# Layer 3 cross-attention: 32-row fp32 score groups in place of bf16 stacks that go through DRAM

**Profile.** How to read it: one execution, slowest core, us unless ns; L and a number is a source line. 1 busy time by engine, 2 the same in 40 slices (tenths; PEclk the granted TensorE clock), 3 DMA queues, 4 the chain that set the end, 5 groups by cost and what they waited for, 6 DMA issues and landing times. The chain is left out here.

```text
span 1127.8 us, 15169 instructions
## 1 busy us (share of the span) xinstructions
PE 824.5 (73%) x5829; PEld 563.7 (50%) x5830; DVE 550.4 (49%) x1176; ACT 278.8 (25%) x443; POOL 120.7 (11%) x113
## 2 busy tenths in 40 slices
PE   4843244088999678896998999999964464788883
PEld 3531122034545367665885666666832353665553
DVE  2787889176787338444322222222287478522223
ACT  2103403013444415651111111111122220112220
POOL 3010001000000102000310000001340000150004
PEclk8965557558999979995999999999987687699997
DMA  8000008341220100006930111111225330622223
GB/s 292 4 0 1 0 9 173 108 119 55 83 66 27 36 14 1 2 3 243 409 138 12 31 38 38 32 34 40 59 76 129 100 89 3 199 89 66 75 66 107
DMA packets 69527, 86.43 MB, mean 77 GB/s; under 512 B 21025, under 2 KB 60945, under 8 KB 67729
## 3 DMA queue, kind: packets, MB, share of 16 engines
q1 hardware_dynamic: 64354, 75.31, 21.5%
q0 software_dynamic: 3072, 8.39, 2.3%
q10 hardware_dynamic: 2032, 1.77, 0.5%
HBM read 60.94 MB, written 20.58 MB: 72 GB/s over the span
## 5 line engine op out<-in xcount | busy, mean ns | idle before, releaser
L1523 PE MATMUL PS<-arena,XN 128*128 x368 | 140.6, 525 | 10.8 <-ACT XN L1595 8.9
L779 DVE TENSOR_REDUCE arena<-PS 128x2 f32<-128x512 f32 x128 | 81.9, 684 | 59.3 <-PE PS L671 58.0
L1475 PE MATMUL PS<-XNT,arena 128*128 128x256 f32 x448 | 105.1, 393 | 0.9 <-ACT CTX L1601 0.9
L1523 PEld LDWEIGHTS PS<-arena,XN 128*128 128x128 f32 x368 | 67.2, 193 | 72.0 <-issue 66.3
L1733 DVE TENSOR_TENSOR CTX<-CTX,PS 128x640 f32<-128x640 f32 (+1 forms) x46 | 26.6, 579 | 152.8 <-ACT CTX L1609 152.8
L742 ACT ACTIVATE arena<-PS 128x1024 f32<-128x1024 f32 x64 | 65.6, 1025 | 130.5 <-PE PS L691 130.5
L1475 PEld LDWEIGHTS PS<-XNT,arena 128*128 128x128 f32 x448 | 88.2, 198 | 14.4 <-ACT CTX L1601 1.8
L671 PE MATMUL PS<-arena 97*128 97x256 bf16 x256 | 49.4, 308 | 55.1 <-DMA arena<-arena 50.6
L1542 PE MATMUL PS<-arena,XN 128*128 x322 | 78.5, 384 | 1.6 <-DVE XN L1737 1.6
L1697 DVE TENSOR_TENSOR arena<-CTX,PS 128x256 f32<-128x256 f32 x56 | 23.6, 421 | 100.0 <-ACT CTX L1589 99.9
L705 PE MATMUL PS<-arena 128*32 128x256 f32 x1024 | 69.1, 388 | 0.0
(11 more groups left out here) (270 smaller groups left out, 1290.1 us busy)
## 6 DMA issues: line engine op xcount, KB each, us to landing
arena<-in_l2f_gate_up SPq DMA_DIRECT2D x10, 1280.0 KB
arena<-in_l2f_down SPq DMA_DIRECT2D x10, 640.0 KB
CTX<-slot_rows SPq DMA_DIRECT2D x46, 128.0 KB, 2.1
arena<-scr_k SPq DMA_DIRECT2D x24, 192.0 KB
arena<-scr_q SPq DMA_DIRECT2D x24, 192.0 KB
arena<-arena SPq DMA_DIRECT2D x1, 3584.0 KB, 22.9
arena<-in_l3f_gate_up SPq DMA_DIRECT2D x10, 352.0 KB
slot_results<-CTX SPq DMA_DIRECT2D x24, 128.0 KB, 1.7
```

The lines of the kernel that those rows point to most:

```text
L779: nc.vector.tensor_reduce(MX[:, b, PC * k:PC * k + PC], PS[:, n % 2, :].rearrange("p (c s) -> p c s", c=PC), AX.X, ALU.max).then_inc(probe ...
L1475: t = nc.tensor.matmul(PS[:, n % 4, half * QUARTER:(half + 1) * QUARTER], WSGU[p // 4][:, c, half * cols + starts[k]:half * cols + starts[ ...
L1523: i = nc.tensor.matmul(GU[:, lo:hi], ROWST[:, t % 2, c, :], WGU[:, bass.ds(expert[t], 1), c, lo:hi], start=(c == 0), stop=(c == DC - 1))
```

**Old kernel.**

| what | number |
| --- | --- |
| median of three runs | 1125.2 us |
| the profiled execution: its own time, and the span of its trace | 1129.65 us, 1127.8 us |
| busy: TensorE, VectorE, ScalarE, GpSimd | 73%, 49%, 25%, 11% of the span |
| the block of layer 3's attention, first to last VectorE instruction | 826.4 to 958.2 us |
| in it: from the last value tile to the first scores | 866.8 to 878.1 us |
| in it: the loop over the batches, first scores to the last statistics | 878.1 to 950.8 us |
| granted TensorE clock in 826 to 842, 842 to 867, 867 to 878, 878 to 945 us | 0.78, 0.88, 0.50, 0.80 |
| one exponential of 128x1024 in the loop | 1.06 us |

**Computes.**

```python
def _L3_xattn_ref(hidden_states, audio_tokens, attention_mask, ...):
    q = proj(hs, Wq, bq, S)          # hs: layernorm of x, 8 x 128 x 256
    k = proj(at, Wk, bk, T)          # at: the context, 8 x 128 x 256
    v = proj(at, Wv, bv, T)
    scores = jnp.einsum('bhsd,bhtd->bhst', q, k) / scale
    scores = jnp.clip(scores, -50.0, 50.0)
    scores = jnp.where(attend, scores, -10000.0)
    scores = jnp.clip(scores, -50.0, 50.0)
    probs = jax.nn.softmax(scores, axis=-1)
    ctx = jnp.einsum('bhst,bhtd->bhsd', probs, v)
    delta = _nan_clean(ctx @ Wo.T + bo)
    rs = jnp.clip(residual_scale, 0.0, RES_SCALE_MAX)
    delta = rs * delta
    delta = (delta - mu) / jnp.sqrt(var + EPS_LN) * ln_gamma + ln_beta
    return delta
```

**Patch.** No bf16 parts and no DRAM scratch: keys stay in SBUF as fp32 (`KT`), and queries are copied twice (`QZ`), each copy with the other 16 of every 32 rows set to zero by a mask column. Four fp32 matmuls of 32 rows each, on the four row groups, give the scores of 8 heads; a unit is a whole batch of 2048 PSUM columns, single-buffered, with clip and exponential in one tile of two slots. ScalarE zeroes the padded value tiles, which GpSimd did. Value tiles are written straight from PSUM with the bias. The output bias is scaled once, so that a batch's delta is one instruction. The closing norm runs in groups of 4, 2 and 2 batches, the first of them inside the loop.

```diff
...
+    NG = 2
     PITCH = P + L3_HD
+    SLOTS = 2
+    GROUPS_OUT = ((0, 4), (4, 2), (6, 2))
...
+    BO = take(D)
+    KT = take(DC * N).rearrange("p (c n) -> p c n", c=DC)
+    QZ = take(DC * NG * N).rearrange("p (c b g t) -> p c b g t", c=DC, b=B, g=NG)
...
+    E = take(SLOTS * 4 * 512).rearrange("p (s j n) -> p s j n", s=SLOTS, j=4)
...
-            for side in range(2):
-                write_parts(sp, T.scr_l3, side, parts[side], first_ready, split_done, written[side])
-            for side in range(2):
-                sp.wait_ge(written[side], 16 * DC * PARTS)
-            for b in range(B):
-                if b >= BUFS:
-                    sp.wait_ge(score_mm, UNITS * (b - BUFS + 1))
-                load_stacks(sp, T.scr_l3, b, STK[0][b % BUFS], STK[1][b % BUFS], L3_H, L3_HD, L3_PAIRED, stack_in[b % BUFS])
+            sp.dma_start(ROWB[:, :, :], T.dram["l3_rows"].unsqueeze(0).to_broadcast([P, 4, D])).then_inc(rows_in, 16)
+            sp.dma_start(MASK[:, :], T.dram["l3_mask"]).then_inc(rows_in, 16)
+            sp.dma_start(RS[:, :], T.dram["l3_rs"].unsqueeze(0).to_broadcast([P, 1])).then_inc(rows_in, 16)
...
-            pool.wait_ge(rstd_ready, 1)
-            nc.gpsimd.memset(padded[:, :], 0.0).then_inc(padded_zeroed, 1)
-            pool.wait_ge(padded_zeroed, 1)
-            nc.gpsimd.memset(stacks[ROWS:P], 0.0).then_inc(stacks_zeroed, 1)
-            pool.wait_ge(stacks_zeroed, 1)
...
+            for k, (first, count) in enumerate(GROUPS_OUT):
+                some = slice(first, first + count)
+                pool.wait_ge(out_var, k + 1)
+                nc.gpsimd.tensor_tensor(T.rstd[:, some], T.vareps[:, some], T.minus_half[:, some], ALU.pow).then_inc(out_rstd, 1)
...
             pe.wait_ge(w_in, 48)
-            for k in range(4):
-                pe.wait_ge(copied, k + 1)
+            for h in range(2):
+                queries(h)
+                values(2 * h)
+                values(2 * h + 1)
+            pe.wait_ge(v_ready, DC * B)
+
+            def scores(b):
+
+                if b % 4 == 0:
+                    pe.wait_ge(qz_act, NG * (b // 4 + 1))
+                    pe.wait_ge(qz_dve, NG * (b // 4 + 1))
+                if b:
+                    pe.wait_ge(clip_ready, b)
                 for c in range(DC):
+                    for j in range(4):
+                        rows = slice(32 * j, 32 * j + 32)
+                        t = nc.tensor.matmul(PS[:, j, c * NG * S:(c + 1) * NG * S], KT[rows, c, b * S:(b + 1) * S],
+                                             QZ[rows, c, b].rearrange("p g t -> p (g t)"), start=True, stop=True)
+                t.then_inc(score_mm, 1)
+            def weigh(b):
+                pe.wait_ge(exp_ready, b + 1)
+                if b == 0:
+                    pe.wait_ge(ones_set, NG)
+                if b >= 2:
+                    pe.wait_ge(att_ready, b - 1)
                 for c in range(DC):
+                    for half, tile in ((0, VZ[2 * b + c]), (1, OZ)):
+                        for g in range(NG):
+                            for j in range(4):
+                                t = nc.tensor.matmul(PS[32 * j:32 * j + 32, 4 + b % 2, half * D + c * S:half * D + (c + 1) * S],
+                                                     tile[:, g * P + 32 * j:g * P + 32 * j + 32],
+                                                     E[:, b % SLOTS, j, (c * NG + g) * S:(c * NG + g + 1) * S],
+                                                     start=(g == 0 and half == 0), stop=(g == NG - 1 and half == 1))
                 t.then_inc(pv_mm, 1)
...
+            for b in range(B):
+                scores(b)
+                if b:
+                    weigh(b - 1)
+                if b >= 2:
+                    project(b - 2)
+            weigh(B - 1)
+            project(B - 2)
+            project(B - 1)
...
+            nc.scalar.activation(padded[:, :], T.ones[:, 0:1].to_broadcast([P, (2 * B + 1) * NG * PITCH]), ACT.Copy,
+                                 scale=0.0).then_inc(padded_zeroed, 1)
...
+            for h in range(2):
+                act.wait_ge(q_mm, 2 * h + 1)
+                for g in range(NG):
+                    nc.scalar.activation(QZ[:, 0, halves(h), g, :], PS[:, 4 + 2 * h, :].rearrange("p (b t) -> p b t", b=4), ACT.Identity,
+                                         scale=HEADS[:, g:g + 1], bias=BQZ[:, 0, g:g + 1]).then_inc(qz_act, 1)
+            for b in range(B):
+                act.wait_ge(clip_ready, b + 1)
+                nc.scalar.activation(E[:, b % SLOTS], E[:, b % SLOTS], ACT.Exp, scale=SCALE).then_inc(exp_ready, 1)
...
-            def split(side):
-                for k in range(4):
-                    dve.wait_ge(copied, 4 * side + k + 1)
-                    cols = slice((k % 2) * HALF, (k % 2 + 1) * HALF)
-                    split_rest(nc, steps, whole[side][:, k // 2, cols], *(parts[side][i][:, k // 2, cols] for i in range(PARTS)), split_done)
-
-            split(0)
-            split(1)
...
+            def value_tiles(p):
+
+                dve.wait_ge(v_mm, p + 1)
+                for b in (2 * p, 2 * p + 1):
+                    for c in range(DC):
+                        nc.vector.tensor_tensor(value_blocks(VZ[2 * b + c], L3_HD),
+                                                PS[:, p, (b % 2) * D + c * P:(b % 2) * D + (c + 1) * P].rearrange("p (j g d) -> p g j d", j=4, g=NG),
+                                                ROWB[:, 0, c * P:(c + 1) * P].rearrange("p (j g d) -> p g j d", j=4, g=NG),
+                                                ALU.add).then_inc(v_ready, 1)
+
+            def masked(h):
+
+                dve.wait_ge(small_in, 16)
+                dve.wait_ge(q_mm, 2 * h + 2)
+                for g in range(NG):
+                    nc.vector.tensor_scalar(QZ[:, 1, halves(h), g, :], PS[:, 5 + 2 * h, :].rearrange("p (b t) -> p b t", b=4),
+                                            BQK[:, 0, 1:2], HEADS[:, g:g + 1], ALU.add, ALU.mult).then_inc(qz_dve, 1)
+
+            for h in range(2):
+                masked(h)
+                value_tiles(2 * h)
+                value_tiles(2 * h + 1)
+            steps.settle()
+
+            def clip(b):
+                dve.wait_ge(score_mm, b + 1)
+                if b >= SLOTS:
+                    dve.wait_ge(pv_mm, b - SLOTS + 1)
+                nc.vector.tensor_scalar(E[:, b % SLOTS], PS[:, 0:4, :], -LIM, UPPER[:, b:b + 1], ALU.max, ALU.min).then_inc(clip_ready, 1)
+
+            def attended(b):
+
+                r = b % 2
+                dve.wait_ge(pv_mm, b + 1)
+                if b >= 2:
+                    dve.wait_ge(out_mm, b - 1)
+                steps.mark(nc.vector.reciprocal(REC[:, r, :], PS[:, 4 + r, D:2 * D]))
+                steps.settle()
+                nc.vector.tensor_tensor(CT[:, r, :], PS[:, 4 + r, 0:D], REC[:, r, :], ALU.mult).then_inc(att_ready, 1)
 
             def delta(b):
 
                 dve.wait_ge(out_mm, b + 1)
-                nc.vector.tensor_tensor(DELTA[:, b, :], PS[:, 6 + b % 2, 0:D], ROWB[:, 1, :], ALU.add).then_inc(delta_ready, 1)
+                nc.vector.scalar_tensor_tensor(out=DELTA[:, b, :], in0=PS[:, 6 + b % 2, 0:D], scalar=RS[:, 0:1], in1=BO[:, :],
+                                               op0=ALU.mult, op1=ALU.add).then_inc(delta_ready, 1)
                 dve.wait_ge(delta_ready, b + 1)
-                steps.mark(nc.vector.tensor_scalar(DELTA[:, b, :], DELTA[:, b, :], RS[:, 0:1], None, ALU.mult))
-                steps.settle()
                 steps.mark(nc.vector.bn_stats(T.bn[:, b, :], DELTA[:, b, :]))
...
+            def group_stats(first, count):
+
+                steps.settle()
+                for b in range(first, first + count):
+                    steps.mark(nc.vector.bn_aggr(T.mv[:, b, :], T.bn[:, b, :]))
+                steps.settle()
+                nc.vector.tensor_scalar(T.vareps[:, first:first + count], T.mv[:, first:first + count, 1], LN_EPS, None, ALU.add).then_inc(out_var, 1)
+                for b in range(first, first + count):
+                    steps.mark(nc.vector.scalar_tensor_tensor(out=DELTA[:, b, :], in0=DELTA[:, b, :], scalar=T.mv[:, b, 0:1],
+                                                              in1=ROWB[:, 2, :], op0=ALU.subtract, op1=ALU.mult))
+
+            def group_add(k):
+
+                steps.settle()
+                dve.wait_ge(beta_added, 1)
+                dve.wait_ge(out_rstd, k + 1)
+                first, count = GROUPS_OUT[k]
+                for b in range(first, first + count):
+                    nc.vector.scalar_tensor_tensor(out=X[:, b, :], in0=DELTA[:, b, :], scalar=T.rstd[:, b:b + 1],
+                                                   in1=X[:, b, :], op0=ALU.mult, op1=ALU.add).then_inc(x_done, 1)
+
+            for b in range(B):
+                clip(b)
+                if b:
+                    attended(b - 1)
+                if b >= 3:
+                    delta(b - 3)
```

(177 more changed lines are left out.)

31 lines of the change are left out of this document (5 added, 26 removed).

**Predicted.** VectorE was to bind the loop: first scores about 857, eight batches some 44 us, last batch near 907, closing groups about 8, X near 915 instead of 958.2. Gain about 43 us, so 1082 us, range 1070 to 1094.

**Effect.** Change in run time: -4.4%.

The changed kernel takes 1077.3 us (median of four runs, 1075.8 to 1079.7) against 1127.7 us for four runs of the kernel before. The ratio is 0.956, with a 95% interval of 0.951 to 0.961, so it is 4 to 5% faster. A longer series of seven runs of the kernel before, taken beside the experiments, has a median of 1124.5 us; against it the changed kernel is 47.2 us faster.

The account below looks back on a forecast made before the run.

Parts of the forecast that it names:

- Scores wait for DRAM before the loop: Before the loop: first scores wait for a stack load until 878.1 us; without it they start about 857, 21 us won.
- Loads hold the loop up: Inside the loop: every other batch or so TensorE, and VectorE with it, idles 4 to 5 us for a stack; the change removes this.
- VectorE binds the new loop: In the changed loop: VectorE sets the pace at some 5.5 to 5.8 us a batch, TensorE's work hidden beside it.
- TensorE's forecast 2, 1 and 1 us: In the loop, per batch: weighing 2 us, scores and projection an estimated 1 us each, hidden beside VectorE.
- The forecast rival: Loop: single-buffered score banks force serial batches, TensorE at low clock, 13 to 14 us each; kernel about 1139 us; slower 0.02.
- The mis-sized term: VectorE's time per loop batch: clip 2.4, reciprocal 1.76, product, delta and statistics 1.3, given as some 5.5 to 5.8 us.
- Normalising beside GpSimd's memsets: Before the loop: normalising took 9.9 us beside memsets now gone; only 1 to 2 us counted, TensorE being busy until 838.
- The closing norm in groups: Loop and block end: first closing group costs about 4 us inside the loop, the remaining ones about 8 after it.

**Why the prediction was right.**

The prediction gave 1082 us, 1070 to 1094; 1077.3 us was measured. The main cause of the outcome is the round trip of keys and queries through DRAM. With the kernel before left as it was, but without the writes and loads, the block of this attention took 101.7 us in place of 131.8: 30.1 of the 47.3 us that the change brought. Leaving out the bf16 splits too, which only that way needs, brought another 6.7 us. The last 10.5 us are the rest of the change. These shares hold for leaving things out in this order; no other order was tried.

- *Scores wait for DRAM before the loop.* The prediction read that from an idle time of 20.4 us of TensorE that a load ended, and put the start of the loop 21 us earlier. It is 22.6 us, in three parts: 11.2 us for the transfers, 7.5 us for the splits, which stood ahead of the value tiles on VectorE, and 3.9 us for the rest. The 20.4 us were not all DRAM's: for the first 9.1 us (857.7 to 866.8) VectorE was still at splits and value tiles. The prediction gave the splits no time of their own; that its size came out is in part luck, since the change removes them together with the transfers.
- *Loads hold the loop up.* The prediction read waits of 4 to 5 us in every other batch or so; the trace of the kernel before has five, of 2.1 to 5.4 us, 20.8 us in all. With the stacks of only two batches loaded, and used for all, the block lost 12.0 us. TensorE's waits for loads had shrunk by 16.6 us, but VectorE waited only 12.2 us less for scores; part of the difference came back as waits of TensorE for VectorE. Without any write or load, the stretch from the first scores to the end was another 6.9 us shorter.
- *VectorE binds the new loop.* Right: with the softmax's reciprocal left out (1.75 us a batch) a batch took 4.26 us in place of 5.23, where TensorE was busy for 96% of the time, and the block took 75.8 us in place of 84.5. TensorE's forecast 2, 1 and 1 us for weighing, scores and projection measured 1.97, 1.15 and 1.13. The forecast rival, a round of scores, clip, exponential and weighing in series at 13 to 14 us a batch, did not come about, as the scores of the next batch wait for the clip alone and run beside the reciprocal. The low clock that it counted on came only at the start of the loop and for the last projection, when the scores and weighings were done.
- *The mis-sized term.* The prediction gave a batch 5.5 to 5.8 us by adding up the lengths of the instructions, though its own terms, 2.4, 1.76 and 1.3, add up to 5.46; it took 5.23. Clip, reciprocal, product, delta and statistics last 5.40 us in the trace, and three of the five start 0.08 us before the one ahead has ended. Its sum is not exact either: 44 us from 857 on and a group of 4 us give 905, where it wrote 907 for the last batch. From the first scores to the product of the last batch it had 50 us, and 48.2 were measured; for what follows it had 8 us, and 7.2 were measured. The start of the loop brought 1.5 us more than forecast. So the block gained 47.3 us in place of the 43.2 forecast (958.2 less 915).
- *Normalising beside GpSimd's memsets.* The prediction counted 1 to 2 us for it. Putting the memset of the value tiles back on GpSimd cost nothing: normalising grew from 2.7 to 6.6 us, but still ended when TensorE was done with the keys. In the old kernel without transfers and splits, which has the memset of the stacks too (3.5 us), it ended 3.4 us after that. The changed kernel's scores come 3.9 us earlier than those of that kernel: for 3.2 us of it the queries start earlier (14.1 us into the block in place of 17.3), and 0.7 us is a shorter wait for the last value tiles (0.98 in place of 1.65). That the memset of the stacks, which goes with the stacks, makes up the 3.2 us is inferred from those rows, and was not tried alone.
- *The closing norm in groups* was counted as part of the sum, 4 us inside the loop and 8 after it. Its order is worth nothing: in one group after the loop the block took the same 84.5 us. The early group fills an idle time of 1.05 us on VectorE, but pushes the last batch back by 2.8 us and saves the same 2.8 us after it.
- The rest of 10.5 us is these 3.9 us at the start and 6.6 us from the first scores on. Of the 6.6, some 5.7 are the loop, an estimate: 0.71 us less time on VectorE in each of eight batches. Which of the larger unit, the single reciprocal and the shorter delta brought how much was not separated.

The Trainium skill, in "SBUF — State Buffer", section "Who interferes with whom", says that a VectorE operation in a two-port mode and a GpSimd operation exclude each other for a whole instruction. The traces fit that: normalising took 2.67 us alone, 6.61 beside one memset of 4.19 us, and 9.89 beside two of 4.19 and 3.54 us, and beside the one memset a single one of its eight instructions took 4.36 us where the seven others took 0.40. Whether normalising runs in such a mode no run here shows.

**What to carry to other kernels.**

Data that is written to DRAM only to be rearranged costs the transfers, the work that prepares them and the buffers' upkeep; price all three, and read the price off the engine that binds the loop, not off the longest wait in the trace. An idle time that a load ends was an upper bound here: 41 us of TensorE's waiting for loads were worth 30. Where one engine is busy nearly without a gap to the end of a stage, less work on it helps (8.7 us for eight reciprocals of 1.75 us); moving its work about, as the grouped norm does, gave nothing.

**What the runs showed of the hardware.**

- A reciprocal of 128x256 on VectorE took 1.75 us and one of 128x128 0.95 us, where a product of 128x256 from the same PSUM took 0.42: from the two lengths, 6.2 ns for each further column.
- A GpSimd memset of 4096 columns took 3.54 us on 32 partitions and on 128 alike.
- A VectorE operation of only 128x8 took 3.70 us beside GpSimd's addition to X, which took 3.82 us; an operation of the same shape shortly after it (836.5 us) took 0.17 us.
- In the changed kernel TensorE's granted clock was 1.00 (2.4 GHz) from 836 to 853 us. Then TensorE waited 0.98 us for value tiles and, after the first scores, 2.55 us for the first clip, and the clock was 0.52, about the lower level of 1.2 GHz, from 856.8 to 862.5 us and 1.00 from 862.5 to 899 us. At the low clock the second scores took 2.09 us and the first weighing 3.63, where later ones took 1.15 and 1.97: 2.6 us in all, an upper estimate of what it cost. Before the change the clock was 0.50 in the idle 11 us ahead of the loop and 0.80 in the loop, a mean of the two levels, where TensorE waited for loads.
